# Two layers of a graph network on one core: one column of gathered rows per round fetched by SyncE

## What was changed

In every round but the first of layer 0, the last column of slot 1 is no longer gathered by POOL: 33 gathers in place of 34. In layer 1 the same holds for slot 1 in all 15 full rounds. SP fetches these columns row by row. DVE first makes two lists of byte offsets (row_bytes) from the source indices of these columns. For each column SP moves one word of each partition into a single partition (stage, one DMA), waits for it, loads 16 words at a time into registers and issues one DMA for each row: 128 DMAs of 256 bytes in layer 0 and of 1024 bytes in layer 1. In layer 0 the rows land in a tile of their own, zx, and ACT copies them into zs[1] after the sums of the slot's last chunk; DVE waits for this copy before the products. In layer 1 the rows land in slot1[1] itself, after its store has landed; DVE waits for them before the last column of slot 1.

On SP the fetch of round i stands in layer 0 behind the background load. In layer 1 a round now begins with the store of slot 0; the background store and the load of the next block, and the staging, follow it, then come the store of slot 1, the fetch for the next round, and the store of slot 2.

```diff
+            def fetch_rows(layer, to, table, width):
+                flat = table.rearrange("(a n) f -> a (n f)", a=1).bitcast(U8)
+                for p0 in range(0, P, RB):
+                    sp.load(rows_at, stage[0:1, layer, p0:p0 + RB])
+                    for k in range(RB):
+                        at_byte = sp.snap(rows_at[k], min_val=0, max_val=(N - 1) * 4 * width)
+                        sp.dma_start(to[p0 + k:p0 + k + 1, :].bitcast(U8), flat[:, bass.ds(at_byte, 4 * width)]
+                                     ).then_inc(row_fetched[layer], 16)
+            def fetch_zx(i):
+                stage_rows(0, i + 1)
+                sp.wait_ge(stage_loaded[0], 16 * (i + 1))
+                wait(sp, zx_copied, i)
+                fetch_rows(0, zx[:, :], zu_rows, F)
...
             with sp.Fori(1, NG - 1) as i:
                 load_zd(i)
                 bg_store(0, i - 1)
                 bg_load(0, i)
+                fetch_zx(i)
...
+            def fetch_row1(i):
+                sp.wait_ge(stage_loaded[1], 16 * (i + 1))
+                wait(sp, r_stored[1], 32 * i)
+                fetch_rows(1, slot1[1][:, C - 1, :], x1, D)
...
+            def rows1_round(i, last_background=False):
+                store_rows1(i, 0)
+                bg_store(1, i)
+                if not last_background:
+                    bg_load(1, i + 1)
+                stage_rows(1, i + 1)
+                store_rows1(i, 1)
+                fetch_row1(i + 1)
+                store_rows1(i, 2)
...
-                for j in range(C):
+                first = isinstance(i, int) and i == 0
+                for j in range(C if s == 0 or first else C - 1):
                     gather(zs[s][:, j, :], zu_rows, idx[s][:, j:j + 1], zs_gathered[s])
...
-                for j in range(C):
+                for j in range(C - 1 if s == 1 else C):
                     gather(slot1[s][:, j, :], x1, idx[s][:, j:j + 1], r_gathered[int(j >= CA)][s])
...
+                    if s == 1 and fetched:
+                        act.wait_ge(row_fetched[0], 16 * P * (i + 1))
+                        act.copy(zs[1][:, C - 1, :], zx[:, :]).then_inc(zx_copied, 1)
...
+                    if s == 1:
+                        wait(dve, zx_copied, i)
                     dve.tensor_tensor(zd[s], zd_full, zs[s], ALU.mult).then_inc(product_done, 1)
...
+                    if j == C - 1 and s == 1:
+                        dve.wait_ge(row_fetched[1], 16 * P * (i + 1))
```

More of the change, by code:

```diff
@@ L77, in gnn_kernel @@
     LOOK = S1 * C
+    RB = 16
+    U8 = mybir.dt.uint8
     NZ = 4
@@ L193, in gnn_kernel @@
         idx = [sb(f"idx{s}", [P, C], I32) for s in range(S1)]
+        row_bytes = [sb(f"row_bytes{k}", [P, n], I32) for k, n in ((0, NCH // 2), (1, NCH // S1))]
+        stage = sb("stage", [1, 2, P], I32)
+        zx = sb("zx", [P, F])
         nidx = [sb(f"nidx{s}", [P, GB], I32) for s in range(2)]
@@ L277, in gnn_kernel @@
         r_stored = sems("r_stored", S1); car1_saved = sem("car1_saved")
+        rows_scaled = sem("rows_scaled"); stage_loaded = sems("stage_loaded", 2); row_fetched = sems("row_fetched", 2)
+        zx_copied = sem("zx_copied")
         DA = 15
@@ L285, in gnn_kernel, with zs_landed @@
         block = ctx.enter_context(nc.Block())
+        def zs_landed(i, s):
+            return 16 * (C + (C - s) * i)
         def edge_cols(dram, c):
@@ L369, in _, with stage_rows @@
             sp.wait_ge(zcar_loaded, 16)
+            rows_at = [sp.alloc_register(f"row{k}") for k in range(RB)]
+            def stage_rows(layer, i):
+                with nc.allow_non_contiguous_dma(reason="a word of each partition"):
+                    sp.dma_start(stage[0:1, layer, :], row_bytes[layer][:, bass.ds(i, 1)]
+                                 ).then_inc(stage_loaded[layer], 16)
+            def fetch_rows(layer, to, table, width):
[6 more added lines that the diff above has]
+                                     ).then_inc(row_fetched[layer], 16)
             def load_zd(i):
@@ L374, in load_zd @@
                     sp.dma_start(zd[s], edge_cols(z_at_start[0:EP, :], 2 * i + s)).then_inc(zd_loaded[s], 16)
+            def fetch_zx(i):
+                stage_rows(0, i + 1)
+                sp.wait_ge(stage_loaded[0], 16 * (i + 1))
+                sp.sem_inc(gate, 1)
+                wait(sp, zx_copied, i)
+                sp.sem_inc(gate, 1)
+                fetch_rows(0, zx[:, :], zu_rows, F)
             load_zd(0)
             bg_load(0, 0)
+            sp.wait_ge(rows_scaled, 2)
+            fetch_zx(0)
             with sp.Fori(1, NG - 1) as i:
@@ L384, in _ @@
             bg_load(0, NG - 1, rows=TAIL)
+            fetch_zx(NG - 1)
             load_zd(NG)
             bg_store(0, NG - 1)
-            with sp.Fori(NG + 1, NCH // 2) as i:
+            fetch_zx(NG)
+            with sp.Fori(NG + 1, NCH // 2 - 1) as i:
                 load_zd(i)
+                fetch_zx(i)
+            load_zd(NCH // 2 - 1)
             def node_in(layer, i, s, rows=P):
@@ L425, in store_rows1 @@
                 sp.dma_start(edge_cols(rows1, c)[:, CA:C, :], slot1[s][:, CA:C, :]).then_inc(r_stored[s], 16)
-            bg_load(1, 0)
[L428 to L435, removed]
+            def rows1_round(i, last_background=False):
[7 more added lines that the diff above has]
+                store_rows1(i, 2)
+            bg_load(1, 0)
+            stage_rows(1, 0)
+            fetch_row1(0)
+            with sp.Fori(0, NG - 1) as i:
+                rows1_round(i)
+            rows1_round(NG - 1, last_background=True)
             for k in range(S1 * NG, NCH):
@@ L798, in background, with weights_of_edges @@
                     background_step(layer, g, b)
-            def weights_of_edges(i, with_background):
+            def weights_of_edges(i, with_background, fetched=True):
                 for s in range(2):
@@ L815, in weights_of_edges @@
                     act.dma_start(edge_cols(rows0, 2 * i + s), row0[s]).then_inc(rows0_stored[s], 16)
-                    act.wait_ge(zs_gathered[s], 16 * C * (i + 1))
+                    act.wait_ge(zs_gathered[s], zs_landed(i, s))
                     act.copy(idx[s][:, :], src_i[:, bass.ds((2 * i + s + 2) * C, C)]).then_inc(idx_ready[s], 1)
@@ L824, in _ @@
                 weights_of_edges(i, True)
-            with act.Fori(NG, NCH // 2) as i:
+            with act.Fori(NG, NCH // 2 - 1) as i:
                 weights_of_edges(i, False)
+            weights_of_edges(NCH // 2 - 1, False, fetched=False)
             scale = 1.0 / float(R) ** 0.5
@@ L1037, in _ @@
                                              ).then_inc(w_dve, 1)
+            for k, step, width in ((0, 2, F), (1, S1, D)):
+                last_cols = src_i[:, 0:NCH // step * step * C].rearrange("p (i c) -> p i c", c=step * C)[:, :, 2 * C - 1]
+                dve.tensor_scalar(row_bytes[k][:, :], last_cols, float(4 * width), None, ALU.mult
+                                  ).then_inc(rows_scaled, 1)
             dve.memset(scar[:, :], 0.0)
@@ L1064, in edge_chunks @@
                     dve.tensor_copy(zcar, zd_full[:, C - 1, :]).then_inc(zcar_saved, 1)
-                    dve.wait_ge(zs_gathered[s], 16 * C * (i + 1))
+                    dve.wait_ge(zs_gathered[s], zs_landed(i, s))
+                    if s == 1:
+                        wait(dve, zx_copied, i)
                     dve.tensor_tensor(zd[s], zd_full, zs[s], ALU.mult).then_inc(product_done, 1)
@@ L1291, in sum_rows @@
                     elif j == CA:
-                        dve.wait_ge(r_gathered[1][s], 16 * (C - CA) * (i + 1))
+                        dve.wait_ge(r_gathered[1][s], 16 * (C - CA - (s == 1)) * (i + 1))
+                    if j == C - 1 and s == 1:
+                        dve.wait_ge(row_fetched[1], 16 * P * (i + 1))
                     if j % GC == 0:
```

## What the kernel has to compute

```python
# layer 0
ZU = einsum('nd,kdr->knr', Z, U)
zs, zd = ZU[:, src, :], ZU[:, dst, :]
logits = (zs * zd).sum(-1) / sqrt(R)
exp_l = exp(logits - segment_max(logits, dst)[:, dst])
alpha = exp_l / (segment_sum(exp_l, dst)[:, dst] + 1e-16)
agg = segment_sum(alpha[..., None] * zs, dst)
ssa = einsum('k,knr,kdr->nd', softmax(head_w), agg, U)
Z_half = 0.5 * Z + 0.5 * ssa
x = layernorm(x + relu(Z_half + 0.5 * (Z_half - Z_half @ Dmat.T @ Dmat) @ Dmat - 0.05))
# layer 1
agg = segment_sum(x[src], dst) / max(count(dst), 1)
x = layernorm(x + relu(agg @ W_l.T + b_l + x @ W_r.T) + x)
```

## The kernel as it stood

| | |
|---|---|
| Runs | 4597.17, 4599.48, 4620.62 us; median 4599.48 |
| Profiled execution | 4618.69 us, span 4616.9 us |
| Busy, share of the span | POOL 73%, DVE 49%, PE 20%, ACT 17% |
| Instructions | POOL 3541, DVE 9483 |
| Layer 0's edges | from 345 to 2280 us of the span |
| Layer 1's edges | from 2466 to 4435 us |
| Moved | 793.61 MB, 172 GB/s |

### Profiler output for the unedited kernel

The page is one execution under the profiler, slowest core; times in us unless marked ns, Lnnn a source line. Parts: engine busy times, 40 slices in busy tenths (PEclk is TensorE's granted clock), DMA queues, the critical chain, the costliest instruction groups (busy, mean ns, idle before and its releaser), DMA issues. The chain is left out here.

```text
span 4616.9 us, 27468 instructions
## 1 busy us (share of the span) xinstructions
PE 930.4 (20%) x3111; PEld 610.2 (13%) x3111; DVE 2277.8 (49%) x9483; ACT 778.7 (17%) x1408; POOL 3353.7 (73%) x3541
## 2 busy tenths in 40 slices
PE   7301101112111000000094211222222221112037
PEld 7201001001001000000042100111111110001025
DVE  2107665665665565566563443443344344334447
ACT  2001001001001000000043222222222222222225
POOL 6677777777777777777565777777777777777765
PEclk6556555555556555555586555555555555555569
DMA  9713333333333222222275666666665666666579
GB/s 350 303 37 120 120 93 94 120 93 94 120 104 96 84 88 77 79 88 88 74 248 192 219 215 236 231 209 215 236 231 206 234 229 207 235 236 213 197 244 316
DMA packets 329803, 793.61 MB, mean 172 GB/s; under 512 B 78246, under 2 KB 216843, under 8 KB 300228
## 3 DMA queue, kind: packets, MB, share of 16 engines
q1 hardware_dynamic: 149906, 378.14, 23.0%
q0 software_dynamic: 139488, 279.69, 20.4%
q10 hardware_dynamic: 40274, 134.62, 7.4%
HBM read 420.40 MB, written 371.83 MB: 172 GB/s over the span
## 5 line engine op out<-in xcount | busy, mean ns | idle before, releaser
L473 POOL DMA_INDIRECT sb_big<-x,sb_idx x1564 | 1481.3, 947 | 513.0 <-issue 476.4
L473 POOL DMA_INDIRECT sb_big<-zu_rows,sb_idx x1564 | 1479.4, 946 | 490.4 <-issue 476.1
L1300 DVE SCALAR_TENSOR_TENSOR ps_V<-ps_V,sb_keepc,sb_big 128x256 f32<-128x256 f32 x1518 | 747.8, 493 | 132.5 <-ACT sb_big L901 79.3
L901 ACT COPY sb_big<-ps_V 128x1024 f32<-128x1024 f32 (+1 forms) x414 | 399.7, 966 | 1309.6 <-DVE ps_V L1300 1306.4
L654 PE MATMUL ps_T<-sb_ident,sb_xg 128*128 128x128 f32 x392 | 114.2, 389 | 2445.3 <-DMA sb_xg<-x 1232.4
L1300 DVE SCALAR_TENSOR_TENSOR ps_V<-ps_E,sb_keepc,sb_big 128x256 f32<-128x256 f32 x46 | 22.7, 492 | 1041.8 <-DMA sb_big<-x,sb_idx 1002.2
L1067 DVE TENSOR_TENSOR sb_big<-ps_V,sb_big 128x2176 f32<-128x2176 f32 x46 | 111.5, 2424 | 591.9 <-DMA sb_big<-zu_rows,sb_idx 591.9
L654 PEld LDWEIGHTS ps_T<-sb_ident,sb_xg 128*128 128x128 f32 x392 | 71.6, 200 | 2502.9 <-issue 1738.1
L1061 DVE TENSOR_TENSOR_SCAN ps_V<-ps_V,sb_big 128x34 f32<-128x34 f32 x2944 | 356.9, 208 | 17.4 <-issue 17.4
L1110 DVE TENSOR_TENSOR_SCAN sb_big<-ps_E,sb_big 128x34 f32<-128x34 f32 x2944 | 355.3, 203 | 1.6
L473 POOL DMA_INDIRECT sb_hn<-rows,sb_nidx x196 | 191.4, 976 | 87.6 <-issue 54.9
(11 more groups left out here) (229 smaller groups left out, 1732.5 us busy)
## 6 DMA issues: line engine op xcount, KB each, us to landing
rows<-sb_big SPq DMA_DIRECT2D x46, 3072.0 KB, 10.6
rows<-sb_big SPq DMA_DIRECT2D x46, 1280.0 KB, 10.5
rows<-sb_big ACTq DMA_DIRECT2D x46, 1224.0 KB, 5.4
z_at_start<-sb_big ACTq DMA_DIRECT2D x46, 1088.0 KB, 8.5
sb_big<-z_at_start SPq DMA_DIRECT2D x46, 1088.0 KB
sb_xg<-in_x_dram SPq DMA_DIRECT2D x42, 768.0 KB
own<-sb_hn SPq DMA_DIRECT2D x28, 896.0 KB, 11.5
sb_big<-own SPq DMA_DIRECT2D x28, 896.0 KB
```

The costliest lines, as they stand in the source:

```text
L473: pool.indirect_dma_start(to, None, table, bass.IndirectOffsetOnAxis(ap=index.bitcast(U32), axis=0), **more).then_inc(done, 16)
L901: act.copy(slot1[s][:, cols, :], V0[:, first_word:first_word + width].rearrange("p (c f) -> p c f", f=D)).then_inc(col_copied, 1)
L1300: dve.scalar_tensor_tensor(out=sums_at(j), in0=before, scalar=keepc[:, j:j + 1], in1=slot1[s][:, j, :], op0=ALU.mult, op1=ALU.add).then_in ...
```

## Expected

POOL's gather issuing, 1.25 us each, was taken to bound both edge phases. Saving 27.5 + 18.8 = 46.3 us from the 4599.5 us median, with SP's fetch fitting beside it, gave 4553 us, range 4543 to 4640.

## Measured

Change in run time: -0.95%.

The changed kernel takes 4574.2 us in the median of 17 runs against 4618.1 us of the kernel before in 17 runs beside it: a ratio of 0.9905, with a 95% interval of 0.9882 to 0.9929, so 33 to 54 us faster. The forecast was 4553 us, 46.3 us or 1.0% under the kernel before. The kernel before was itself slower on this occasion, 4618.1 us where the forecast started from 4599.5, so the two differences are to be compared: 43.9 us measured, 46.3 us forecast. The time of 4574.2 us lies at the upper end of the case "gain whole" (4543 to 4576) for that reason.

What follows compares the result with a forecast made beforehand.

Steps and rivals of the forecast that it cites:

- gain whole: Outcome case for the whole kernel: the full 46.3 us saving arrives, time between 4543 and 4576 us; chance 0.64.
- What is removed: POOL's gathers in both layers: 22 x 1.2505 = 27.5 us and 15 x 1.2516 = 18.8 us saved, together 46.3 us.
- The price of a row: SP's cost per fetched row: 0.25 us DMA plus 0.11 us move and gaps, 0.36 us; 128 rows 46.1 us.
- The register load: On SP, eight loads of 16 words per fetched column, taken at 1.2 us each, 9.6 us.
- The rest of SP's round: SP in layer 0 besides rows and register loads: 13.7 us before the first load, 4.1 us for loop head and stall.
- The margin of 10.3 us: Layer 0: SP's round of 73.5 us against the 83.8 us that POOL's 67 gathers give it.
- The cover: Layer 0: 54 us of SP's lag absorbed before POOL is late: 22 us before zd, DVE's 11, slot's 21.
- rival 1: SP becomes the bound of layer 0 above 0.44 us a row; 4622 up to 4877 us and more, chance 0.19.
- What would show it: Trace signs: right, POOL's beat 1.25 us, SP's rows under 60 us; wrong, POOL, DVE or ACT waits, or longer beat.
- Layer 1: Rows between stores of slots 1 and 2 fit, with 40 us of cover for slot 2's store; 18.8 us gain kept.
- The prices from outside the trace: Skill figures for SP: 0.43 us a DMA, 0.54 us a row; floor of 0.6 us a register load.
- rival 2: POOL's beat or DMA engines eat the gain, rows in 16 pieces: 4600 us; shares 0.11 with rival 1 near 0.50 us.

Runs made afterwards that it cites:

- the fetch alone: Changed kernel's layer-0 fetch kept, but POOL gathers all 34 columns too and layer 1 is as before; against the kernel before, ratio 1.0017 (0.9986 to 1.0047).
- loads_of_8: The changed kernel with 8 words to a register load in place of 16; ratio 0.9926 (0.9892 to 0.9959) to the kernel before.
- loads_of_4: The changed kernel with 4 words to a register load in place of 16; ratio 1.0130 (1.0082 to 1.0177) to the kernel before.

## Looking back

### Why the prediction was right, and where its working failed

**What is removed: right.** 22 and 15 gathers at a beat of 1.25 us; the stretches fell by 27.3 and 18.3 us where 27.5 and 18.8 were worked out. The beat didn't move, which the fetch alone shows best.

**The price of a row: too low.** I had 0.25 us for the DMA and 0.11 for one move and two gaps. SP's row instructions in the changed kernel:

```profile
L394 SPq MOVE sb_zx<-zu_rows x2816: 29/29/43, 350.8 to 2137.6; - x188
L394 SPq DMA_DIRECT2D sb_zx<-zu_rows x2816: 224/225/1031, 350.9 to 2137.7; - x188
L394 SPq MOVE sb_big<-x x1920: 29/29/38, 2431.4 to 4238.4; - x192
L394 SPq DMA_DIRECT2D sb_big<-x x1920: 237/241/345, 2431.4 to 4238.5; - x192
```
```profile
L393 SPq MOVE  x4736: 34/34/48, 350.8 to 4238.4; - x198
```

The DMA takes 0.225 us, less than the one-row DMA of the earlier trace rows. But there are two moves to each, one written (line 393) and one that every DMA with an address from a register brings along, as the zd loads do in the earlier trace rows; I had counted one of them. 0.225 + 0.034 + 0.029 and three gaps of 0.04 make 0.41 us. In the round at 680.31 the seven register loads between the rows take 8.6 of 62.03 us, so a row is 0.42 us. My 0.36 put 46.1 us where 53 to 54 were.

**The register load: right by luck.** 1.2 us was the middle of 0.03 and 2.4, measured 1.230 for 16 words; that it grows with the words I didn't know, and it spoilt two expectations.

**The rest of SP's round.** From the zd load to the first register load I had 13.7 us; it is 15.9 (663.21 to 680.31 less the load of 1.23). The difference lies ahead of the block's store: both zd loads now go out together, and the store starts 2.5 us behind the first of them (665.72), where I had 0.4. From the store on it is 13.4 us, as worked out (13.3). The loop head costs 2.9 us (from the last row, out at 742.34, to 745.25), with my 4.1 for it and a stall. In sum that round takes 82.0 us, and the mean of rounds 1 to 12 is 83.2, not 73.5. The margin of 10.3 us, on which the forecast rested, was half a microsecond: the forecast came out because the sum still fell below POOL's round, and a price of 0.43 us a row would have put SP above it.

**The cover: too large.** I let rival 1 absorb 54 us before POOL feels it. Most of that is used up by the change from the start: round 0 fetches too, so the zd loads of round 1 go out at 413.8 us and not from 359.8 us on, and DVE waits for zd in 15 rounds. What was left is some 10 us, by loads_of_8 and loads_of_4. The mechanism, lag per round less a fixed cover, is as I wrote it.

**What would show it: half wrong.** I named DVE's wait for zd and ACT's wait for the rows as signs that rival 1 had come. Both are there, 233.5 and 118.0 us, and POOL doesn't wait: they show that SP is late, not that lateness is paid. Only a POOL wait shows that. The signs of being right fared no better where they spoke of SP and DVE: the 128 rows took 62.03 us, not under 60, SP hardly waits for DVE at the zd load any more (7.8 us in place of 1740.5), and DVE's idle before the products fell from 591.9 to 383.0 us in all, not by little. The signs on POOL held.

**Layer 1: right in the sum, wrong in a step.** Rows and store of slot 2 fit (SP's fetches begin 126.2 us apart, at 2790.19 and 2916.43 us, POOL's pace). The cover was smaller than the 40 us that I gave it. The last part of slot 2's store in the changed kernel, the median landing of such a part, and POOL's first gather into slot 2 behind it:

```profile
2852.63 0.38 SPq L473 DMA_DIRECT2D rows<-sb_big  x1
```
```profile
rows<-sb_big SPq DMA_DIRECT2D x46, 1280.0 KB, 11.0
```
```profile
2887.14 0.95 POOL L528 DMA_INDIRECT sb_big<-x,sb_idx  x1 [0.30 <-issue]
```

The store lands near 2863.6 us, which leaves 23.5 us. And the moved background load, which I passed over with a sentence, is what makes it fit; at its old place the change would have been 2% slower than the kernel before. I costed each transfer's lateness against one cover and never followed the ring from rows to block to ACT to slot 1's store and back to the rows.

**The prices from outside the trace.** The 512 cycles of the Trainium skill (DMA: Bandwidth & Descriptors, the table in "Why a DMA increments its semaphore by 16 and not by 1") at the 1.2 GHz that the Trainium skill gives for SP (Advanced Engine Details and Errata, "Clock Domains") make an estimate of 0.43 us for the DMA alone. The trace has 0.225 us for 256 bytes and 0.241 for 1024, and the trace decides. The Trainium skill states a floor of 0.6 us for a register load (DMA: Bandwidth & Descriptors, "Latency and other measured facts"). The trace of loads_of_4 is below it, 0.557 us for four words in the median and 0.457 at the least, and the 0.056 us a word are not in that floor.

### What to carry to other kernels

When one engine's beat sets a phase, work can be moved from it to another queue at no cost, up to the round in which that queue itself is full; count every instruction of the moved step there, register moves and loads too, since a margin of 10 us over 128 rows is gone with 0.08 us a row. Past that edge, once some 10 us of cover are used up, nearly every microsecond of lag per round is paid, in every round. And look for rings: a long block of transfers put ahead of a load that some engine needs before it can free what the block waits for slows the whole loop, though each delay on its own seems covered.

### What the runs showed of the hardware

A row of 256 or 1024 contiguous bytes goes out as one data packet and one packet for the semaphore, not in the 16 pieces that rival 2 reckoned with. The hardware queue of SP before and then in the changed kernel (packets, MB, share of 16 engines):

```profile
q1 hardware_dynamic: 149906, 378.14, 23.0%
```
```profile
q1 hardware_dynamic: 164706, 380.87, 23.5%
```

The 14,800 packets more are 4736 rows x 2 and 37 stagings x 144 (128 words and 16 semaphore packets). Their sizes in the two traces bear it out: on this queue there are 2816 more of 256 bytes, 1920 more of 1024, and 10,064 more of 4 (4736 + 37 x 144). So the transfers weigh little, the queue's share rises from 23.0% to 23.5%, and SP's issuing is what a row costs. A register load's time grows with its words, 0.557, 0.781, 1.230 and 2.122 us for 4, 8, 16 and 32. The row DMA takes about the same on ACT's queue: 0.218 us in the median, and 0.39 to 0.47 us a row with its moves and gaps (21.22 and 25.07 us less two register loads, 1.30 us each there, over 48 rows), where SP needs 0.42.
